# Queries and keys in channel-major order, split and kept in DRAM, in a fused attention and expert kernel

## The diff under test

The projection keeps channels on the partitions and takes 512 tokens at a time; the q and k weights are sorted into even and odd channels, so each rope operation works on whole 128x512 tiles, with cosine and sine tables spread over the heads by GpSimd and turned on TensorE. During the experts GpSimd splits the 32 resulting tiles into a high part and the rest and stores both in the DRAM tensor `qk_parts` (16.8 MB in all, 64 stores). Each pair is then loaded from there to `turned` by 12 DMAs (1.5 MB), one pair ahead on SP's queue; for the first pair, half of them are on ACT's queue. The constant rows of ones are written once by GpSimd. The staging on GpSimd, the turning on TensorE and ScalarE's copies inside attention are gone. The weights and small parameters at the start are issued from ACT's queue in place of SP's.

```diff
...
+def token_chunk(c):
+    return c % B * S + c // B * TC
+def token_tile(k):
+    return token_chunk(k // 4) // P + k % 4
...
-            if qh == 0 and kt % 2:
-                uses.append(("T", 2, kt // 2))
...
+    parts = nc.dram_tensor("qk_parts", [2, 4, P, TOK], F32, kind="Internal").ap()
+    qk = sb("qk", [P, 4, TOK])
...
+    def wide(i, j):
+        n, t0 = ((3, 2 * TC), (1, 3 * TC), (3, 3 * TC), (2 * j, S + 3 * TC))[i]
+        t0 += S * j if i < 3 else 0
+        return qk[:, n, t0:t0 + TC]
...
+    def load_pair(eng, m, p, roles):
+        for role in roles:
+            dst = (qT, kT)[role][p].bitcast(F32)
+            for r in range(B):
+                for j, part in enumerate(((0, 0, 1), (0, 1, 0))[role]):
+                    row = r * HR + j * HD
+                    eng.dma_start(dst[row:row + HD, :],
+                                  parts[part, 2 * role:2 * role + 2, ds(m * (HD // 2), HD // 2), r * S:(r + 1) * S]
+                                  ).then_inc(s_kq, 16)
...
-        sp.dma_start(rw, router_w.rearrange("(c p) e -> p c e", p=P)).then_inc(s_aux, 16)
...
-        sp.dma_start(wq_nat, w_qkv.rearrange("(c p) d -> p c d", p=P)).then_inc(s_w, 16)
-        sp.dma_start(wo_nat, w_out.rearrange("(c p) d -> p c d", p=P)).then_inc(s_w, 16)
...
+            if isinstance(m, int) and m == 0:
+                load_pair(sp, 1, 1, (0, 1))
+            elif not isinstance(m, int) or m < NPAIR - 1:
+                sp.wait_ge(s_pv, STEPS * m)
+                load_pair(sp, m + 1, 1 - p, (0, 1))
...
+        sp.wait_ge(s_dn, NBLK - 1)
+        sp.wait_ge(s_ones, 2)
+        for i in range(2):
+            sp.wait_ge(s_his[i], 16 * 2 * NC)
+        sp.wait_ge(s_los, 16 * 4 * NC)
+        load_pair(sp, 0, 0, (1,))
+        sp.wait_ge(s_ones, 4)
...
+        pool.wait_ge(s_tab, 16)
+        for i in range(4):
+            for j, v in enumerate((cos, sin)):
+                dst = wide(i, j).rearrange("p (t h i) -> p t h i", t=4, h=NH)
+                nc.gpsimd.tensor_copy(dst, spread(v[:, 4 * i:4 * i + 4, j::2], 2, NH)).then_inc(s_wide, 1)
+        pool.wait_ge(s_wide, 8)
+        pool.wait_ge(s_wcp, 3)
+        for c in range(DC):
+            for x in range(2):
+                src = wT[:, c, :].rearrange("p (h e) -> p h e", e=3 * HD)[:, :, x * HD:(x + 1) * HD]
+                dst = wqk[:, c, 2 * x:2 * x + 2, :].rearrange("p r (h i) -> p r h i", h=NH)
+                nc.gpsimd.tensor_copy(dst, src.rearrange("p h (i r) -> p r h i", r=2)).then_inc(s_wqk, 1)
...
+        def split(k):
+            c, n = k // 4, k % 4
+            pool.wait_ge(s_rope, 2 * c + n // 2 + 1)
+            if k >= 2:
+                pool.wait_ge(s_his[k % 2], 16 * (k // 2))
+            t0 = token_chunk(c)
+            x0 = qk[:, n, t0:t0 + TC]
+            nc.gpsimd.tensor_copy(high[k % 2].bitcast(F32R), x0).then_inc(s_hi, 1)
+            pool.wait_ge(s_hi, k + 1)
+            pool.dma_start(parts[0, n, :, t0:t0 + TC], high[k % 2]).then_inc(s_his[k % 2], 16)
+            nc.gpsimd.tensor_tensor(x0.bitcast(F32R), x0, high[k % 2], ALU.subtract).then_inc(s_lo, 1)
+            pool.wait_ge(s_lo, k + 1)
+            pool.dma_start(parts[1, n, :, t0:t0 + TC], x0).then_inc(s_los, 16)
+        pool.wait_ge(s_hT, 1)
+        for k in range(4 * NC):
+            split(k)
...
+        def ones_rows(p, before):
+            for j in range(2):
+                rows = kT[p].bitcast(F32)[(2 * j + 1) * 32:(2 * j + 2) * 32, :]
+                nc.gpsimd.memset(rows, 1.0).then_inc(s_ones, 1)
+                pool.wait_ge(s_ones, before + j + 1)
+        pool.wait_ge(s_lo, 4 * NC)
         pool.wait_ge(s_dn, NBLK - 1)
+        ones_rows(0, 0)
...
-            for u in range(4):
-                if not isinstance(m, int) or m > 0 or u > 1:
-                    until(s_tr, 8 * m + 2 * u - 2)
-                c0 = HD if u < 2 else 0
-                lo, again = (2, 1) if u < 2 else (1, 2)
-                src = qk[:, ds(2 * m, B), u % 2 * HT:(u % 2 + 1) * HT, c0:c0 + HD]
-                dst = stg[u % 2].rearrange("p t (r c) -> p r t c", c=HR)
-                def part(j):
-                    return dst[:, :, :, j * HD:(j + 1) * HD]
-                nc.gpsimd.tensor_copy(part(0).bitcast(F32R), src).then_inc(s_pch, 1)
-                nc.gpsimd.tensor_copy(part(again).bitcast(F32R), src).then_inc(s_pch, 1)
-                until(s_pch, 8 * m + 2 * u + 2)
-                nc.gpsimd.tensor_tensor(part(lo), src, part(0), ALU.subtract).then_inc(s_prt, 1)
...
+        act.dma_start(wq_nat, w_qkv.rearrange("(c p) d -> p c d", p=P)).then_inc(s_w, 16)
+        act.dma_start(wo_nat, w_out.rearrange("(c p) d -> p c d", p=P)).then_inc(s_w, 16)
+        act.dma_start(rw, router_w.rearrange("(c p) e -> p c e", p=P)).then_inc(s_aux, 16)
...
+        def qk_tile(k):
+            t = token_tile(k)
+            if k >= 2:
+                act.wait_ge(s_ytr, k - 1)
+            nc.scalar.activation(yn[k % 2], x_all[:, t, :], ACT.Identity, scale=rstd[:, t:t + 1],
+                                 bias=mean[:, t:t + 1]).then_inc(s_yn, 1)
+            if k > 0:
+                copy_turned_xn(k - 1)
+        def copy_turned_xn(k):
+            c, j = k // 4, k % 4
+            act.wait_ge(s_ytr, k + 1)
+            if c >= 2 and j == 0:
+                act.wait_ge(s_qkm, 2 * (c - 1))
+            nc.scalar.copy(ynT[c % 2][:, :, j * P:(j + 1) * P], two(bank[k % 2][:, 0:D])).then_inc(s_yT, 1)
+        def rope_table(i):
+            act.wait_ge(s_rtm, i + 1)
+            if i >= 2:
+                act.wait_ge(s_qkr, 4 * (i - 1))
+            for j, bk in enumerate(QK_BANKS[5 * i % 3]):
+                ins = nc.scalar.copy(rope_tab[i % 2][:, j, :], bank[bk])
+            ins.then_inc(s_rtc, 1)
...
-        def copy_turned(m, p, j, held):
-            act.wait_ge(s_tr, 8 * m + j + 1)
-            dst = (kT if j < 4 else qT)[p]
-            nc.scalar.copy(dst[:, j % 4 * 512:(j % 4 + 1) * 512], bank[held]).then_inc(s_tc, 1)
...
-                    if qh == 0 and kt % 2 and not last:
-                        copy_turned(m + 1, 1 - p, kt // 2, places["T", 2, kt // 2][0])
...
-        for j in range(8):
-            copy_turned(0, 0, j, RING[j % 3])
+        for i in range(2):
+            act.wait_ge(s_his[i], 16 * 2 * NC)
+        act.wait_ge(s_los, 16 * 4 * NC)
+        load_pair(act, 0, 0, (0,))
...
+        def rope_table(i):
+            if i > 0:
+                qk_freed(5 * i - 3)
+            else:
+                pe.wait_ge(s_wide, 8)
+            for j in range(2):
+                for a in range(4):
+                    ins = mm(bank[QK_BANKS[5 * i % 3][j]][:, a * P:(a + 1) * P], wide(i, j)[:, a * P:(a + 1) * P], ident,
+                             start=True, stop=True)
+            ins.then_inc(s_rtm, 1)
...
+        def products(c):
+            pe.wait_ge(s_yT, 4 * (c + 1))
+            for x in range(2):
+                u = 5 * (c // 2) + 1 + 2 * (c % 2) + x
+                if u >= 3:
+                    qk_freed(u - 3)
+                if u == 2:
+                    pe.wait_ge(s_pos, 1)
+                for eo, bk in enumerate(QK_BANKS[u % 3]):
+                    for h in range(DC):
+                        ins = mm(bank[bk], wqk[:, h, 2 * x + eo, :], ynT[c % 2][:, h, :], start=(h == 0), stop=(h == DC - 1))
+                ins.then_inc(s_qkm, 1)
+        pe.wait_ge(s_wqk, 2 * DC)
+        for k in range(NT):
+            c, j = k // 4, k % 4
+            pe.wait_ge(s_yn, k + 1)
+            if k >= 2:
+                pe.wait_ge(s_yT, k - 1)
+            for h in range(DC):
+                ins = tp(bank[k % 2][:, h * P:(h + 1) * P], yn[k % 2][:, h * P:(h + 1) * P], ident)
+            ins.then_inc(s_ytr, 1)
+            if j == 0 and c > 0:
+                products(c - 1)
+                if c % 2 == 0:
+                    rope_table(c // 2)
+        products(NC - 1)
...
-        def turn_parts(m, p, j, dst):
-            pe.wait_ge(s_prt, 4 * m + j // 2 + 1)
-            for i in range(4):
-                ins = tp(dst[:, i * P:(i + 1) * P], stg[j // 2 % 2][:, j % 2 * 4 + i, :], ident)
-            ins.then_inc(s_tr, 1)
...
+                if half == 2 and e == 0:
+                    pe.wait_ge(s_kq, 16 * LOADS * (m + 2))
...
-                    if qh == 0 and kt % 2 and not last:
-                        turn_parts(m + 1, 1 - p, kt // 2, take("T", 2, kt // 2))
...
-        for j in range(8):
-            if j >= 3:
-                pe.wait_ge(s_tc, j - 2)
-            turn_parts(0, 0, j, bank[RING[j % 3]])
+        pe.wait_ge(s_kq, 16 * LOADS)
...
-        def rope(t, p):
-            dve.wait_ge(s_qkm, t + 1)
-            src = bank[2 + p].rearrange("p (g d) -> p g d", d=HD)
-            pair = bank[2 + p].rearrange("p (g i r) -> p g i r", i=HD // 2, r=2)
-            turned = rope_s[p].rearrange("p (g i r) -> p g i r", i=HD // 2, r=2)
-            G = 2 * NH
-            if later(t):
-                dve.wait_ge(s_rope, t - 1)
```

(204 more changed lines are left out.)

3 lines of the change are left out of this document (removed).

## What the kernel has to compute

```python
xn = layernorm(x)
# attention branch
qkv = einsum('bsd,ed->bse', xn, w_qkv)          # head h: 16 q, 16 k, 16 v channels
q, k = rope(q), rope(k)                         # pairs (even, odd) turned by an angle of the position
probs = softmax(einsum('bhqd,bhkd->bhqk', q, k))
attn = einsum('bhqk,bhkd->bhqd', probs, v) @ w_out.T
# expert branch
xf = layernorm(xn) * ln_g + ln_b
scores, idx = top_k(xf @ router_w, 2);  gate = softmax(scores)
y = sum over e of gate_e * expert_e(xf)         # layernorm, W1, W2, x1 * silu(x2), Wo, clips
out = x + attn + y
```

## The kernel as it stood

| what | measured |
|---|---|
| median of 3 runs | 2596.76 us |
| the profiled execution: its own time, its span | 2597.47 us, 2595.6 us |
| busy: PE, DVE, ACT, POOL | 2475.1, 1958.0, 1301.1, 278.5 us |
| shares of the chain that ended last | PE 82%, DVE 12%, POOL 3% |
| line 845 on PE (turning the parts) | x512, median 273 ns, then one each 140 ns |
| 1300 to 1400 us: busy PE, DVE, ACT | 97.96, 89.58, 73.30 us |
| idle of DVE before line 1248 (row maxima), put down to PE line 861 | 151.0 us |
| start: statistics done on DVE; weights turned on PE; first square root seen by DVE | 23.66 us; 24.74 to 28.47 us; 31.16 us |
| DVE work for rope of one tile, lines 1145, 1151, 1157 | 0.68, 0.75, 0.68 us |

### One profiled run, no edit

How to read it: one execution, slowest core, us unless ns; L and a number is a source line. 1 busy time by engine, 2 the same in 40 slices (tenths; PEclk the granted TensorE clock), 3 DMA queues, 4 the chain that set the end, 5 groups by cost and what they waited for, 6 DMA issues and landing times.

```text
span 2595.6 us, 38826 instructions
## 1 busy us (share of the span) xinstructions
PE 2475.1 (95%) x13494; PEld 1434.9 (55%) x13494; DVE 1958.0 (75%) x3866; ACT 1301.1 (50%) x1627; POOL 278.5 (11%) x364
## 2 busy tenths in 40 slices
PE   5778999999999999999999999999999999999999
PEld 4437888888888888443334334334333433433335
DVE  6774555555555555888988998898898899899874
ACT  2621111111111111177777777777777777777774
POOL 0270000000000001010001001001000104412400
PEclk9888999999999999599999999999999999999999
DMA  7035555544555552000000000000010002201201
GB/s 258 31 124 196 176 179 179 177 170 171 173 172 175 179 174 77 5 1 1 2 1 2 1 2 1 1 2 1 3 65 2 1 1 34 34 11 24 34 1 66
DMA packets 125277, 188.37 MB, mean 73 GB/s; under 512 B 18368, under 2 KB 101216, under 8 KB 125024
## 3 DMA queue, kind: packets, MB, share of 16 engines
q1 hardware_dynamic: 112864, 169.89, 19.0%
q0 software_dynamic: 12288, 16.82, 3.2%
HBM read 153.05 MB, written 33.10 MB: 72 GB/s over the span
## 4 chain that ended last, share of the span: by engine, by line
PE 82%; DVE 12%; POOL 3%; issue 2%; SPq 1%; ACT 1%; DMA 1%; ACTq 0%; DVEq 0%; POOLq 0%
PE bank L861 20%; PE bank L887 19%; PE sc L792 16%; DVE r L1248 10%; PE bank L803 10%; PE bank L792 5%; PE sc L872 4%; PE bank L845 3%; POOL slot_rows L459 1%; POOL slot_rows L465 1%; PE sc L737 1%; PE bank L855 1%; PE sc L777 1%; PE sc L939 1%; PE bank L732 0%
## 5 line engine op out<-in xcount | busy, mean ns | idle before, releaser
L1248 DVE TENSOR_REDUCE r<-bank 128x1 f32<-128x512 f32 x2048 | 1286.3, 683 | 153.0 <-PE bank L861 151.0
L658 ACT ACTIVATE r<-sc 128x1024 f32<-128x1024 f32 x1024 | 992.7, 1022 | 269.9 <-PE sc L872 261.9
L861 PE MATMUL bank<-turned 48*128 48x512 f32 x2048 | 786.0, 482 | 32.2 <-DVE r L1248 8.6
L861 PEld LDWEIGHTS bank<-turned 48*128 48x128 f32 x2048 | 323.8, 188 | 702.1 <-DVE r L1248 559.4
L887 PE MATMUL bank<-r 128*17 128x512 f32 x4096 | 540.8, 600 | 0.1
L872 PE MATMUL sc<-turned 50*128 50x512 f32 x2048 | 486.6, 417 | 2.0 <-ACT r L658 2.0
L630 ACT ACTIVATE r<-r 128x512 f32<-128x512 f32 x156 | 98.4, 631 | 674.0 <-DVE r L1185 674.0
L792 PE MATMUL sc<-r 128*128 128x256 f32 x1872 | 425.2, 380 | 2.2 <-ACT r L619 2.2
L792 PEld LDWEIGHTS sc<-r 128*128 128x128 f32 x1872 | 356.9, 191 | 51.6 <-ACT r L619 2.9
L803 PE MATMUL bank<-r 128*128 128x256 f32 x1248 | 275.8, 379 | 2.2 <-DVE r L1199 2.2
L872 PEld LDWEIGHTS sc<-turned 50*128 50x128 f32 x2048 | 254.7, 186 | 30.9 <-ACT r L658 11.5
(11 more groups left out here) (145 smaller groups left out, 1259.9 us busy)
## 6 DMA issues: line engine op xcount, KB each, us to landing
r<-in_L_ffn_W_dram SPq DMA_DIRECT2D x78, 1024.0 KB, 6.3
r<-in_L_ffn_Wo_dram SPq DMA_DIRECT2D x39, 1024.0 KB, 5.6
slot_rows<-qk SPq DMA_DIRECT2D x13, 771.0 KB, 15.5
r<-slot_rows SPq DMA_DIRECT2D x39, 256.0 KB, 5.4
slot_out<-r SPq DMA_DIRECT2D x39, 256.0 KB, 2.2
r<-in_L_attn_x_dram SPq DMA_DIRECT2D x4, 1024.0 KB, 11.2
qk<-in_L_attn_x_dram SPq DMA_DIRECT2D x4, 1024.0 KB, 10.5
out_dram<-qk SPq DMA_DIRECT2D x16, 256.0 KB, 2.1
```

Of the source, the lines that this page charges most:

```text
L658: nc.scalar.activation(pexp[kt % 2][s], sc[s], ACT.Exp).then_inc(s_exp, 1)
L861: mm(dst, qT[p][r * HR:r * HR + SROWS, q0:q0 + P], kT[p][r * HR:r * HR + SROWS, k * 512:(k + 1) * 512], start=True, stop=True).then_inc(s_ ...
L1248: V.tensor_reduce(mx[:, r, t, k:k + 1], bank[held], AX_X, ALU.max).then_inc(s_mr, 1)
```

## Expected

TensorE and VectorE were taken to bound attention together. Turning removed 65, handover -2, earlier start 4, experts -3 summed to 64 us saved, so 2533 us, range 2515 to 2553.

## Timing with the edit

Change in run time: +3.6%.

The changed kernel takes 2689.64 us, median of 4 runs (2686.05 to 2695.91), beside 2597.31 us for the kernel before (median of 4): ratio 1.0355, 95% interval 1.0328 to 1.0381. The profiled execution has a span of 2691.3 us and a mean granted clock of 0.933.

What follows compares the result with a forecast made beforehand.

Steps and rivals of the forecast that it cites:

- the loads that replace the turning would land in time: In attention, each pair's loads were said to have a whole pair, over 80 us, to land; no cost was counted.
- The handover: Between the last expert block and the first maximum, twelve loads of 1.5 MB were estimated at 8 us, 2 more than before.
- The turning's price: In attention, removing turning from TensorE was to save 4.34 us for each of fifteen pairs, 65 us in all.
- The earlier weights: At the start, weights arriving before the statistics are done were to bring some 4 us, passed on by routing and scatter.
- The projection of queries and keys: Ahead of the experts, its end was called off the path, since TensorE waits 23.4 us for scattered rows after it.
- VectorE's operations: In the projection's rope, 96 operations of 0.68 us, 65 us, were to replace 32 tiles of 2.11, 68 us.
- the stores: In the experts, 16.8 MB of stores and GpSimd's splits were allowed to cost 3 us.
- The way to a slower kernel: Stores delay the experts' weights; if TensorE waited all 89 us, 2621 us; slower by over 0.2% was given 0.04.

## Afterwards

### Why the prediction was wrong

It forecast 2533 us, range 2515 to 2553; the kernel took 2689.64.

**The step that failed: the loads that replace the turning would land in time.** The change replaces TensorE's turning of each pair's queries and keys by loads one pair ahead. The prediction gave these loads "a whole pair (over 80 us)", and took no term for them inside attention. The deadline is in fact key tile 11 of the pair's first half, when the maxima of the next pair begin, about 30 us after the loads are issued; the kernel's function `maxima_of` says so. And the loads took 32 us: the changed kernel moved them at 51 GB/s with a DMA share of 0.13, as much as two of sixteen engines. The source of such a load has an outer dimension of 2 (the even and the odd channels), 8 rows each.

**The main cause of the slower kernel is that each of these loads kept only two of the sixteen DMA engines busy and so landed late; this was isolated.** With nothing changed but the layout in DRAM, so that the same load reads 16 rows from one outer dimension, it ran at a share of 0.99 and 144 GB/s, and the kernel took 2553.42 us, 1.7% faster than before in place of 3.6% slower. With the old layout and each load issued as two of 8 rows, the share was 0.48 and the kernel took 2561.18 us, 1.4% faster than before. From the first maximum to the end the changed kernel took 1615.8 us, these two 1494.3 and 1494.0: the late loads cost 121.6 us in attention, and 18.9 us more at the handover (32.7 us for 13.8). The Trainium skill's page "DMA: Bandwidth & Descriptors", section "Why a DMA increments its semaphore by 16 and not by 1", states that a DMA uses the largest number of engines up to 16 that divides the slowest dimension other than 1 of both its access patterns. By that rule the three forms use 2, 16 and 8 engines; the shares of 0.13, 0.99 and 0.48 agree.

**How 2 us of waiting became 7.** In a pair at 1224 us TensorE idled 2.19 us for the load, and then its clock was granted at 0.50 (1.2 GHz) for about 13.6 us. The first half took 50.99 us, the second 44.25. Once the load came in time, both the wait and the half clock were gone and the halves were equal. This pair isn't the whole account: in four pairs with GpSimd's gathers beside the load TensorE waited up to 11.1 us. In attention it waited 67.4 us in all; that leaves 54 of the 121.6 us, in first halves whose granted clock averaged 0.84 to 0.96.

**The handover.** The prediction put the first pair's twelve loads at 8 us between the last expert block and the first maximum, 2 more than before, and gave no rate for them. This term was mis-sized: it was 32.7 us, 26.4 more than before. With the loads of 16 rows it was 13.8 us, still 5.8 more than the estimate.

**The turning's price was nearly right.** It was read as 4.34 us a pair, 65 us in all, from the two halves of one pair of the kernel before. With the loads in time (16 rows each) the stretch from the first maximum to the end shrank by 1551.9 - 1494.3 = 57.6 us. The half that had the turning went from 48.30 to 44.26 us, and the other grew from 43.95 to 44.26 (means of 14 pairs); why it grew was not found.

**Small terms.** The earlier weights were forecast to bring 4 us. With the loads of 16 rows the scatter began at 104.16 us, 3.9 sooner than before (108.02), but the experts began only 2.3 us sooner (200.13 for 202.47). With the weights put back behind the input it began at 106.80 us, in a profile with a stretch of half clock, so the earlier weights alone account for 2.6 us at most, and what brought the rest wasn't found. In the profile of the changed kernel the scatter began at 110.14 us, as the clock was granted at 0.50 from about 19 to 49 us. The same start ran at 1.00 in the profiles of both kernels with faster loads, so I take no cause for it from the change. The projection of queries and keys was said to end off the path, with 23.4 us to spare. It used up all of them: in the changed kernel TensorE idled 5.4 us ahead of the experts, released by rope on VectorE, and the experts began 3.4 us later than before. VectorE's operations kept their number and price, as forecast, but it waited 36.6 us for products of whole 512-token chunks (26.1 and 10.5 us for the two kinds of bank), where it had waited 13.2. In the experts 3 us were allowed for the stores, and the DMA share rose to 0.88 beside them; it was 2.0 us, and 6.2 us with 16 rows. The way to a slower kernel that the prediction named, stores that delay the experts' weights, did not happen; in its sum, 2597 - 67 + 89 + 2, the handover's 2 us stand twice, as the 67 already holds them.

### What to carry to other kernels

Before work is moved from an engine to a load, find the instruction that first uses the data and count from the issue to it, and take the rate from the load's own shape, not from the kernel's other loads: a few rows and a small outer dimension can leave most DMA engines out. A DMA share that stands still at a simple fraction of 16 while a load is late (0.13 here) points to this fault. And a short wait on TensorE is to be priced with what the clock takes afterwards: in the pair with a wait of 2.19 us that was twice the wait, over all of attention about 54 us beside 67.4 us of waiting.

### What the runs showed of the hardware that was not expected

Eight times the engines did not give eight times the rate. At shares worth two, eight and sixteen engines the loads moved 51, 76 and 144 GB/s, that is 26, about 10 and 9 per engine, for the same rows of 8 KB. Something other than the number of engines limits the two wider forms. It isn't the issue: SP's queue issued the twelve loads of 16 rows in 6.55 us and the 24 of 8 rows in 10.18 us, and they took about 11 and 21 us. No run told the destination's few partitions from the source in DRAM, so it stays open.

With GpSimd's gathers beside a load on two engines, first halves took 58.1 to 58.5 us, and 47.3 to 52.6 us without them. With the loads of 16 rows the halves beside the gathers lasted 44.3 us like the others.

A wait of 2.19 us on TensorE was followed by about 13.6 us at a granted clock of 0.50, and 12.63 us of idle time at the start of another run by no fall at all.
